# Statistics of the first stage in two halves, work moved to ScalarE, and feed-forward constants filled in during the state projections

## What was changed

In the first stage the statistics are taken for tiles 0 to 31 first. The 16 spans begin once these and eight more tiles' sums are there, and the sums of the other 24 tiles are taken between the first four spans; the second half's roots follow at spans 4 and 6. Both halves of the copy out of PSUM become one instruction of ScalarE, and the multiplication of `gain` by 1 - decay moves from VectorE to ScalarE; VectorE makes `drive` three spans behind. The loops are written out instead of running in registers.

The block `load_ffn_constants` is gone. The tensors of the feed-forward part are allocated ahead of the scan's (`reserve`), in places that are free during the state projections, and the loads, the split of the weights, and the fill of `kst` are issued within `project_states`. The load of the first eight tiles is issued there too, after the last store of x1 has landed and ahead of the store of the statistics. Four of the eight tiles are normalised there, the other four by VectorE at the start of batch 0's projections; the ones in `values` are written by ScalarE there.

The diff, cut to its core (removed lines that stand in the kernel above are cut first):

```diff
@@ -111,15 +99,18 @@
         PT = TILES // PARTS
         x_in = [sem(f"x_in{c}") for c in range(PARTS)]
         const_in, stats_own, var_ready, root_ready = sem("const_in"), sem("stats_own"), sem("var_ready"), sem("root_ready")
-        decay_ready = sem("decay_ready")
-        xn_ready, xnT_psum, xnT_ready, z_psum, z_ready, drive_own, xnT_act = (
-            sem("xn_ready"), sem("xnT_psum"), sem("xnT_ready"), sem("z_psum"), sem("z_ready"), sem("drive_own"), sem("xnT_act"))
+        decay_ready, away_ready = sem("decay_ready"), sem("away_ready")
+        xn_ready, xnT_psum, xnT_ready, z_psum, z_ready, gain_ready = (
+            sem("xn_ready"), sem("xnT_psum"), sem("xnT_ready"), sem("z_psum"), sem("z_ready"), sem("gain_ready"))
         sums = sb("sums", [P, TILES, 6])
         s = {n: sb(f"st_{n}", [P, TILES]) for n in ("a", "b", "c", "d", "e", "mean", "var", "root", "rstd")}
         xn = sb("xn", [P, 2, 4, D])
         wg = sb("wg", [P, DH, D])
         xnT_ps = ps("xnT_ps", [P, 2, DH, SPAN])
         z_ps = ps("z_ps", [P, 2, DH, SPAN])
+        HT = TILES // 2
+        half = lambda h: {n: a[:, h * HT:(h + 1) * HT] for n, a in s.items()}
+        at = lambda g: slice(g * SPAN, (g + 1) * SPAN)
         block = ctx.enter_context(nc.Block())
 
         @block.sync
@@ -139,109 +130,110 @@
         def _(vec):
             own = Steps(stats_own)
 
-            for c in range(PARTS):
-                vec.wait_ge(x_in[c], 32)
-                for t in range(c * PT, (c + 1) * PT):
+            def sum_tiles(tiles):
+
+                for t in tiles:
+                    if t % PT == 0:
+                        vec.wait_ge(x_in[t // PT], 32)
                     own.add(nc.vector.bn_stats(sums[:, t, :], X[:, t, :]))
-            statistics(nc, vec, own, s, sums, lambda ins: ins.then_inc(var_ready, 1), TILES)
-
+
+            def spread_of(h):
+
+                statistics(nc, vec, own, half(h), sums[:, h * HT:(h + 1) * HT, :], lambda ins: ins.then_inc(var_ready, 1), HT)
+
+            def inverse_of(h):
+
+                vec.wait_ge(root_ready, h + 1)
+                inverse_root(nc, vec, own, half(h), HT)
+                own.wait(vec)
+
+            def normalised(g):
+
+                if g >= 2:
+                    vec.wait_ge(xnT_psum, g - 1)
+                for j in range(4):
+                    t = 4 * g + j
+                    ins = nc.vector.tensor_scalar(xn[:, g % 2, j, :], X[:, t, :], s["mean"][:, t:t + 1], s["rstd"][:, t:t + 1],
+                                                  ALU.subtract, ALU.mult)
+                ins.then_inc(xn_ready, 1)
+
+            def driven(g):
+
+                vec.wait_ge(gain_ready, DH * (g + 1))
+                for m in range(DH):
+                    nc.vector.scalar_tensor_tensor(out=drive[:, m, at(g)], in0=drive[:, m, at(g)], scalar=vec_in[:, V_BR + m:V_BR + m + 1],
+                                                   in1=gain[:, m, at(g)], op0=ALU.subtract, op1=ALU.mult)
+
+            sum_tiles(range(0, HT))
+            spread_of(0)
+            sum_tiles(range(HT, HT + 8))
             vec.wait_ge(decay_ready, 1)
-            own.add(nc.vector.tensor_scalar(k["away"][:], k["keep"][:], -1.0, 1.0, ALU.mult, ALU.add))
...
+            nc.vector.tensor_scalar(k["away"][:], k["keep"][:], -1.0, 1.0, ALU.mult, ALU.add).then_inc(away_ready, 1)
+            inverse_of(0)
+            for g in range(SPANS):
+                normalised(g)
+                if g < 4:
+                    sum_tiles(range(HT + 8 + 6 * g, HT + 14 + 6 * g))
+                if g == 4:
+                    spread_of(1)
+                if g == 6:
+                    inverse_of(1)
+                if g >= 3:
+                    driven(g - 3)
+            for g in range(SPANS - 3, SPANS):
+                driven(g)
 
         @block.scalar
         def _(act):
-
-            act.sem_inc(z_ready, 4)
-            act.wait_ge(var_ready, 1)
-            nc.scalar.activation(s["root"][:], s["var"][:], ACT.Sqrt).then_inc(root_ready, 1)
+            def root_of(h):
+                act.wait_ge(var_ready, h + 1)
+                nc.scalar.activation(half(h)["root"], half(h)["var"], ACT.Sqrt).then_inc(root_ready, 1)
+
+            def copied(g):
+                act.wait_ge(xnT_psum, g + 1)
+                nc.scalar.activation(drive[:, :, at(g)], xnT_ps[:, g % 2, :, :], ACT.Identity).then_inc(xnT_ready, 1)
+
+            root_of(0)
             act.wait_ge(const_in, 48)
             nc.scalar.activation(k["keep"][:], vec_in[:, V_DECAY:V_DECAY + DH], ACT.Sigmoid).then_inc(decay_ready, 1)
-
...
+            act.wait_ge(away_ready, 1)
+            copied(0)
+            for g in range(SPANS):
+                if g + 1 < SPANS:
+                    copied(g + 1)
                 for m in range(DH):
-                    act.wait_ge(z_psum, 2 * g + m + 1)
-                    nc.scalar.activation(gain[:, m, bass.ds(g * SPAN, SPAN)], z_ps[:, u, m, :], ACT.Sigmoid,
+                    act.wait_ge(z_psum, DH * g + m + 1)
+                    nc.scalar.activation(gain[:, m, at(g)], z_ps[:, g % 2, m, :], ACT.Sigmoid,
                                          bias=vec_in[:, V_BG + m:V_BG + m + 1]).then_inc(z_ready, 1)
-
-            first_half(0, 0)
-            over_spans(act, body)
+                for m in range(DH):
+                    act.wait_ge(z_ready, DH * g + m + 1)
+                    nc.scalar.activation(gain[:, m, at(g)], gain[:, m, at(g)], ACT.Copy, scale=k["away"][:, m:m + 1]).then_inc(gain_ready, 1)
+                if g == 2:
+                    root_of(1)
 
         @block.tensor
         def _(pe):
-            def turn(g, u):
+            def turn(g):
 
                 pe.wait_ge(xn_ready, g + 1)
                 for m in range(DH):
                     for j in range(4):
-                        ins = nc.tensor.transpose(xnT_ps[:, u, m, j * P:(j + 1) * P],
-                                                  xn[:, u, j, m * P:(m + 1) * P], k["ident"][:])
+                        ins = nc.tensor.transpose(xnT_ps[:, g % 2, m, j * P:(j + 1) * P], xn[:, g % 2, j, m * P:(m + 1) * P], k["ident"][:])
                 ins.then_inc(xnT_psum, 1)
 
-            def body(g, u, is_first, is_last, ends):
-                if not is_last:
-                    turn(g + 1, 1 - u)
-
+            pe.wait_ge(const_in, 48)
+            turn(0)
+            for g in range(SPANS):
+                if g + 1 < SPANS:
+                    turn(g + 1)
                 pe.wait_ge(xnT_ready, g + 1)
-                pe.wait_ge(xnT_act, g + 1)
-                pe.wait_ge(z_ready, 2 * g + 2)
+                if g >= 2:
+                    pe.wait_ge(z_ready, DH * (g - 1))
                 for m in range(DH):
                     for q in range(DH):
-                        ins = nc.tensor.matmul(z_ps[:, u, m, :], wg[:, q, m * P:(m + 1) * P],
-                                               drive[:, q, bass.ds(g * SPAN, SPAN)], start=(q == 0), stop=(q == DH - 1))
+                        ins = nc.tensor.matmul(z_ps[:, g % 2, m, :], wg[:, q, m * P:(m + 1) * P], drive[:, q, at(g)],
+                                               start=(q == 0), stop=(q == DH - 1))
                     ins.then_inc(z_psum, 1)
-
-            pe.wait_ge(const_in, 48)
-            turn(0, 0)
-            over_spans(pe, body)
 
 
 def lanes_of(ap, g):
@@ -462,6 +454,7 @@
         o_ps = ps("o_ps", [P, 2, 4, D])
         const_in, own, scaled_ready, sums_psum, added_ready = (
             sem(n) for n in ("const_in", "own", "scaled_ready", "sums_psum", "added_ready"))
+        w_in, first_ready, ones_ready, arrived, ahead_in = (sem(n) for n in ("w_in", "first_ready", "ones_ready", "arrived", "ahead_in"))
 
 
         hs_ready, h_psum, h_taken, o_psum, x1_ready, xb_ready, var_ready, root_ready = (
@@ -481,6 +474,15 @@
             sp.dma_start(bo[:], k["in_bo"]).then_inc(const_in, 16)
             for u in range(SLOTS):
                 sp.dma_start(x1[:, u, :, :], xv[:, u % 2, u // 2, :, :]).then_inc(x_in[u], 16)
+            sp.dma_start(k["whole"][:], k["in_wqkv"].rearrange("(k p) e -> p k e", p=P)).then_inc(w_in, 16)
+            for dst in ("bgate", "lower", "member", "bv"):
+                sp.dma_start(k[dst][:], k["in_" + dst]).then_inc(arrived, 16)
+            sp.wait_ge(ones_ready, 1)
+            for j in range(2):
+                at = HALF * j + ROWS
+                for slot in range(2):
+                    sp.dma_start(k["kst"][at:at + 2, slot, :, :].bitcast(F32).rearrange("p a (c t) -> p (a c) t", t=SPAN),
+                                 k["all_ones"][0:2, :].unsqueeze(1).to_broadcast([2, PAIRS * L // SPAN, SPAN])).then_inc(arrived, 16)
             with sp.Fori(0, SPANS // SLOTS - 1) as i:
                 for u in range(SLOTS):
                     sp.wait_ge(x1_ready, i * SLOTS + u + 3)
@@ -494,12 +496,14 @@
             for u in range(SLOTS):
                 sp.wait_ge(x1_ready, SPANS - SLOTS + u + 3)
```

(79 more changed lines are left out.)

19 lines of the change are left out of this document (1 added, 18 removed).

## The program it belongs to

```python
x = x + _L0_attn_ref(_layernorm(x, axis=-1), decay, Wr, br, Wg, bg, Wo, bo, ln_w, ln_b)
x = x + _L0_ffn_ref(_layernorm(x, axis=-1), W_qkv, b_qkv, W_gate, b_gate, W_experts, b_experts)

# _L0_attn_ref
decay_factor = jax.nn.sigmoid(decay)
one_minus = 1.0 - decay_factor
z = jax.nn.sigmoid(jnp.einsum('bld,ed->ble', x, Wg) + bg)
def step(h, inp):
    x_t, z_t = inp
    pred_x = h @ Wr.T + br
    error = x_t - pred_x
    h_new = decay_factor * h + one_minus * (z_t * error)
    return (h_new, h_new)
y = all h over time
y = _layernorm(y) * ln_w + ln_b
return jnp.einsum('bld,ed->ble', y, Wo) + bo

# _L0_ffn_ref: 16 heads of 16, top 2 of 8 experts
q, k, v = split(x @ W_qkv + b_qkv)
attn_out = softmax(q k^T / sqrt(16)) v
gate = jax.nn.softmax(x @ W_gate + b_gate, axis=-1)
return attn_out + sum over the top 2 experts of gate * (x @ W_experts[e] + b_experts[e])
```

## The kernel as it stood

| | before |
|---|---|
| time, median of 3 runs | 2844.57 us (2838.91 to 2845.8) |
| the profiled execution: its own time | 2844.99 us |
| its span in the trace | 2843.0 us |
| TensorE busy (share of the span) | 2669.4 us (94%) |
| ScalarE busy | 2349.6 us (83%) |
| VectorE busy | 1172.0 us (41%) |
| GpSimd busy | 325.3 us (11%) |
| granted TensorE clock, mean | 0.982 |
| DMA | 149.51 MB, mean 53 GB/s |

### Its profile

One profiled execution on the slowest core, in us unless ns is written; L12 is line 12 of the kernel. 1 busy time (PEld: TensorE's weight loads), 2 busy tenths in 40 slices (PEclk: granted clock), 3 DMA queues, 4 the chain that ended last, 5 costly groups with the idle time before them and its releaser, 6 DMA issues.

```text
span 2843.0 us, 49735 instructions
## 1 busy us (share of the span) xinstructions
PE 2669.4 (94%) x17696; PEld 1300.3 (46%) x17696; DVE 1172.0 (41%) x2469; ACT 2349.6 (83%) x3176; POOL 325.3 (11%) x564
## 2 busy tenths in 40 slices
PE   4888896699999999999999999999999999999999
PEld 2577785453333334533333345333333453333333
DVE  7877778662222223622222236222222362232222
ACT  2577874169999998699999986999999869999998
POOL 0277782400000000100000001000000010000000
PEclk9999998899999999999999999999999999999999
DMA  3000002680404001914040008140400081404000
GB/s 123 4 0 0 0 0 89 230 205 17 57 1 72 1 9 35 233 21 57 1 72 1 8 32 232 25 57 1 72 1 8 24 240 25 57 1 57 1 9 23
DMA packets 78293, 149.51 MB, mean 53 GB/s; under 512 B 9816, under 2 KB 39768, under 8 KB 73368
## 3 DMA queue, kind: packets, MB, share of 16 engines
q1 hardware_dynamic: 78104, 146.96, 23.0%
HBM read 95.35 MB, written 51.45 MB: 52 GB/s over the span
## 4 chain that ended last, share of the span: by engine, by line
PE 76%; DVE 3%; ACT 1%; issue 1%; DMA 0%; DVEq 0%; ACTq 0%
PE att_pv_ps L1045 33%; PE att_s_ps L1034 24%; PE att_x_ps L1066 14%; PE pr_q_ps L766 2%; PE att_x_ps L1054 1%; PE pr_v_ps L775 1%; DVE pr_piece L875 1%; DVE pr_peaks L877 0%; ACT att_probs L1101 0%; PE pr_xT_ps L747 0%; ACT pr_piece L806 0%; DMA pieces<-pr_piece 0%; DVE xt L832 0%; PE pr_xT_ps L762 0%; ACT xt L791 0%
## 5 line engine op out<-in xcount | busy, mean ns | idle before, releaser
L1101 ACT ACTIVATE att_probs<-att_s_ps 128x1024 f32<-128x1024 f32 x2048 | 1939.2, 1031 | 139.4 <-PE att_s_ps L1034 84.8
L1045 PE MATMUL att_pv_ps<-att_probs,values 128*17 128x512 f32 x8192 | 984.8, 598 | 0.0
L1034 PE MATMUL att_s_ps<-qst,kst 50*128 50x512 f32 x4096 | 737.7, 443 | 4.3 <-ACT att_probs L1101 3.1
L1139 DVE TENSOR_TENSOR att_biased<-att_x_ps,att_bpair 128x512 f32<-128x512 f32 x256 | 177.0, 692 | 1130.7 <-PE att_x_ps L1066 1115.1
L1034 PEld LDWEIGHTS att_s_ps<-qst,kst 50*128 50x128 f32 x4096 | 327.8, 185 | 652.7 <-ACT att_probs L1101 612.7
L1066 PE MATMUL att_x_ps<-att_wp,xt 128*128 128x512 f32 x1536 | 425.9, 412 | 0.0
L1045 PEld LDWEIGHTS att_pv_ps<-att_probs,values 128*17 128x17 f32 x8192 | 187.4, 96 | 484.7 <-issue 296.9
L1066 PEld LDWEIGHTS att_x_ps<-att_wp,xt 128*128 128x128 f32 x1536 | 268.7, 188 | 113.7 <-issue 69.3
L328 PE MATMUL sweep_pred<-state,wr 128*128 128x128 f32 x2048 | 271.1, 287 | 49.7 <-DVE state L313 31.1
L328 PEld LDWEIGHTS sweep_pred<-state,wr 128*128 128x128 f32 x2048 | 247.3, 197 | 74.2 <-DVE state L313 53.9
L360 POOL TENSOR_TENSOR sweep_free<-sweep_kept,drive 128x128 f32<-128x128 f32 x512 | 248.9, 513 | 180.5 <-ACT sweep_kept L336 179.4
(11 more groups left out here) (139 smaller groups left out, 1120.8 us busy)
## 6 DMA issues: line engine op xcount, KB each, us to landing
pieces<-pr_piece SPq DMA_DIRECT2D x64, 512.0 KB, 4.0
qst<-pieces SPq DMA_DIRECT2D x72, 256.0 KB
kst<-pieces SPq DMA_DIRECT2D x72, 256.0 KB
xy<-in_x SPq DMA_DIRECT2D x16, 512.0 KB, 7.6
proj_x<-in_x SPq DMA_DIRECT2D x16, 512.0 KB, 4.0
x<-proj_x SPq DMA_DIRECT2D x16, 512.0 KB, 2.9
acc<-x SPq DMA_DIRECT2D x16, 512.0 KB, 5.5
att_wpair<-in_wexp SPq DMA_DIRECT2D x16, 512.0 KB, 24.7
```

The source lines that it names most:

```text
L1034: ins = nc.tensor.matmul(s_ps[:, u % BANKS, h, :], kst[rows, g % 2, pair, kt * P:(kt + 1) * P], qst[rows, g % 2, pair, it * SPAN:(it + 1) ...
L1045: ins = nc.tensor.matmul(pv_ps[32 * h:32 * h + VC, :], values[:, kt, g * GH + h, :], probs[:, (2 * key + h // 2) % SLOTS_OF_PROBS, h % 2, ...
L1101: nc.scalar.activation(probs[:, u % SLOTS_OF_PROBS, :, :], s_ps[:, u % BANKS, :, :], ACT.Exp, scale=HD ** -0.5).then_inc(a["exp_done"].sem, 1)
L1139: nc.vector.tensor_tensor(biased[:], x_ps[:], bpair[:, g % 2, :], ALU.add).then_inc(a["x_taken"].sem, 1)
```

## On the chip

Run time stayed within half a per cent, down by 0.47%.

| | before | after |
|---|---|---|
| time, median | 2842.93 us (5 runs, 2838.91 to 2845.8) | 2830.99 us (5 runs, 2830.03 to 2833.46) |
| ratio to before, 95% interval | | 0.9953 [0.9939, 0.9967] |
| the profiled execution: its own time | 2844.99 us | 2830.99 us |
| its span | 2843.0 us | 2829.1 us |
| mean granted TensorE clock | 0.982 | 0.982 |

The kernel became faster, by 0.47% by the ratio (interval 0.33% to 0.61%) and by 11.9 us by the medians; the two profiled executions are 13.9 us apart. In 30 later executions the kernel before had a median of 2844.58 us, and by that the change is worth 13.6 us.

What follows compares the result with a forecast made beforehand. The prediction took attention as bound by TensorE and untouched, with TensorE also busy without a gap in the first stage. Gains of 8.5 and 8 us summed to 16.5, from 2844.6 to 2828 us, in 8 of 10 cases between 2821 and 2836.

Steps and rivals of the forecast that it cites:

- TensorE sets the pace, so the earlier start is what counts.: First stage: TensorE is busy without a gap, so moving work off VectorE shortens a span little; the earlier start counts.
- The gain of the first stage: 8.5 us.: First stage: TensorE's last gate matmul, which ended at 108.47 us, should end near 100, a gain of 8.5 us.
- The first normalised tiles: First stage: they come at about 25.3 instead of 35.06 us, 9.8 earlier, with 24 sums gone from ahead of them.
- ScalarE's table load: First stage: one of the two waits for a table is hidden under the eight extra sums; no separate size given.
- The second group of transposes: First stage: the sums put between the first spans delay the second span by some 1.3 us.
- the factor on ScalarE: End of the first stage: ScalarE's two multiplications should take about 0.4 us more than VectorE's 0.88.
- The gain between the stages: 11 us less 3 for the load in the queues.: Statistics' store to first feed-forward matmul: removing the block saves 11 us, the 1 MB load costs about 3; gain 8.
- The sum: 16.5 us at the end.: Whole kernel: the gains of both stretches sum to 16.5 us, from 2844.6 to 2828 us, 0.6% faster.

## Review

### Why the prediction was right, and which of its terms were off

**The main cause.** The gain comes from two stretches ahead of the attention. In the first stage TensorE begins earlier and runs at the same pace, so that its last gate matmul ends 10.6 us earlier (97.88 instead of 108.47) and the sweeps of the recurrence begin 9.6 us earlier. Between the stages the block of constants is gone, and from the statistics' store to the first matmul of the feed-forward part it is 9.8 us instead of 18.2, another 8.5. Of these 18.1 us, 1.2 were lost between the sweeps' start and the store and 3.0 in the feed-forward part, which leaves the 13.9 by which the two profiled executions differ. The medians of five executions each differ by 11.9 us, and 30 later executions of the kernel before make it 13.6. Each part alone made the kernel faster: the first stage by 5.5 us (0.9981 [0.9970, 0.9993]), the constants by 3.9 us (0.9980 [0.9969, 0.9991]). Together that is 9.4; the intervals leave open whether the two at once give more than their sum.

**"TensorE sets the pace, so the earlier start is what counts."** Right. With all the moved work on ScalarE but the statistics still taken in one piece, the last gate matmul ended at 107.18 us and the kernel was not faster (1.0019 [1.0008, 1.0031]). With the halves but the work left on VectorE it ended at 99.63, and the sweeps began at 107.26, 8.8 us earlier than before (116.05). The new first stage, with the moved work, ended its gate matmuls at 98.80 and began the sweeps at 107.64 in an otherwise unchanged kernel, so the move to ScalarE gave nothing that was left at the sweeps. It made VectorE idle (19.8 to 12.0 us busy of 20), which was worth nothing that shows, since VectorE could put off the making of `drive` by three spans and take its sums meanwhile.

**The gain of the first stage: 8.5 us.** The right size; the profile shows more than the change gives. The first normalised tiles came 12.2 us earlier, not 9.8. Of the 2.4 us between, 1.4 are the earlier start of VectorE's second group of sums (9.60 instead of 11.01), and that start depends on the execution: the old first stage had it at 9.95 with the constants moved, and the new one at 10.66 with TensorE kept busy later on. Most of the rest is a term that the forecast left out: the instructions behind the sums work on half of the tiles and take less, 1.2 instead of 1.5 us up to the variance and 1.3 instead of 1.7 behind the root. That VectorE no longer waits 1.84 us for ScalarE's table load, as its next eight sums (2.70 us) cover it, was in the forecast. Over all profiles the last gate matmul ended at 108.47 and 106.97 us with the old first stage and between 97.88 and 98.80 with the new, 9.4 us earlier in the mean. The second group of transposes waited 1.22 us for VectorE and its sums, as forecast (1.3). At the end the factor on ScalarE took 0.44 us more, forecast 0.4. But the sweeps' first matmul followed the last gate matmul by 8.6 us, where it had been 7.6: some 0.6 us more than the factor's, for which no cause was found.

**The gain between the stages: 11 us less 3 for the load in the queues.** Right in both. The statistics' store, behind the 1 MB load, landed in 4.6 us instead of 1.8, and the transposes came 7.2 us after its issue instead of 4.2; with the load issued behind the statistics it was 1.8 and 4.2 again. The Trainium skill's page "DMA: Bandwidth & Descriptors", section "Queues, rings and completion order", says that on each DMA engine the descriptors of one issuing engine are taken in ring order; the trace agrees, with these times. Yet those 3 us can't be had by changing the order: the normalisations then waited 3.28 us for the load, and began 8.3 us after the store's issue instead of 8.1.

**The sum: 16.5 us at the end.** This is the step that missed, if within the range. The forecast took the lead at the feed-forward part's start for the lead at the end, and put what follows at nothing. The lead was 16.9 us there, and 13.9 at the end of the profiled execution (11.9 by the medians). The same 14,996 matmuls were busy for 2249.4 us instead of 2245.1, and the part took 3.0 us longer. What the traces show of it is TensorE's clock. At 0.50, its lower level of 1.2 GHz, it stood for 39.4 us of the part before and for 52.6 after. In eight profiles of kernels with these same matmuls TensorE's busy time rises with this time at the lower clock without exception, from 2245.1 us at 39.4 to 2252.1 at 56.1. The first 1.4 us of the 3.0 were lost at once: the clock was 0.50 when the part began, after a wait for the statistics, and in the second five us it was 0.82 before and 0.53 after, so that eight transposes took 1.91 us instead of 1.09 (at 568.39 before and 552.93 after, the third group of matmuls was 15.5 us ahead). The lead was 15.3 us when the second batch began and 13.5 when the third did; the first 10 us of the second batch's projections had a mean clock of 1.00 before and 0.83 after. It isn't the work moved to the start of batch 0: a kernel with the new first stage alone, without that work, had the clock at 0.50 in the second five us and took 2291.7 us for the part, and it kept only 5.7 us of the 12.0 by which it led. The Trainium skill's page "TensorE: Matmul & The Clock Gate", section "What's actually happening", says that when the clock rises depends on where the first matmul falls in the activity monitor's own rhythm, and differs from run to run; by that, a part that starts at another moment is at times longer and at times shorter. The traces fit it but don't prove it.

**What stays open.** The clock was not held at one level by any of these kernels, so that it is the cause is read from the traces and not shown by a change. An attempt to hold it up by 14 us of extra matmuls failed: it was 0.50 at the feed-forward part's first matmul nevertheless. The clock isn't all of it either, as the kernel with the load moved took 9.0 us more for the part than before at 6.2 us more of busy time. Executions of one kernel differ by as much as is asked for here: 30 of the kernel before lie between 2838.39 and 2852.38 us, and the 9 with the lowest mean clock have a median 5.7 us above that of the 12 with the highest. So how the 3.0 us of two profiles divide between the change and these two executions is not known. The kernel that only moved work was 6.4 us slower though its first stage was no slower. In its trace 3.9 us are lost in the projection of the states, in unchanged code, where the same 392 matmuls were busy for 84.2 us instead of 80.3 at a mean clock of 0.88 instead of 0.93; whether that holds for its ten executions, and what lowered the clock, was not found.

### What to carry to other kernels

Where one engine sets the pace of a pipeline, ask when it can start, not how much its helpers do: beginning on half of the statistics started the next stage 8.8 us earlier, and taking two fifths of the work off the full helper started it no earlier than that. Count a helper's slack over the whole stage, with what it may put off, and not by the span. A lead of some us at one event isn't one at the end: four profiles of the same code took 2285.3 to 2291.8 us for one part, and an effect of 4 to 6 us needed nine or ten runs to be told. Before a part is called slower by the change, compare TensorE's busy time for the same matmuls and how long the clock stood at its lower level.

### What the runs showed of the hardware

- A 64 KB store issued 1.1 us after a 1 MB load from the same engine landed in 4.6 us instead of 1.8. The load itself took 5.4 us.
- TensorE's granted clock was 1.00 through 14 us of uninterrupted matmuls, and 0.50 from 544.19 on, after 3.1 us with 0.33 us of work. It stayed there for 10 us, of which TensorE was busy for 8.
- The same 14,996 matmuls were busy for 2245.1 us where the clock stood at 0.50 for 39.4 us, and for 2252.1 where it did for 56.1, and the six profiles between lie in the same order. The same 392 matmuls were busy for 80.3 us at a mean clock of 0.93 and for 84.2 at 0.88.
- Stretches of the same code differed between four kernels by 7.7 us (419.8 to 427.5) and by 6.5 us (2285.3 to 2291.8).
